# LayerNorm statistics in a two-stream decoder kernel: epsilon and the shift move from GpSimd to VectorE

### What does this kernel compute?

```python
def _layernorm(x, axis=-1, eps=1e-05):
    m = jnp.mean(x, axis=axis, keepdims=True)
    v = jnp.var(x, axis=axis, keepdims=True)
    return (x - m) / jnp.sqrt(v + eps)
```

### What does the change do?

VectorE adds epsilon at the end of `statistics`. GpSimd keeps the power alone. The negated mean is no longer stored: one VectorE instruction, `scalar_tensor_tensor`, forms (mean * -1) * rstd. It stands at the head of `normalise_high`, and for the second normalisation of the cross-attention in layer 1, which has no `normalise_high`, right behind `statistics` in the same step.

```diff
@@ -112,7 +112,7 @@
         self.v = self.arena.cut([P, self.V_ROWS, self.V_PITCH])
         self.kept = self.arena.at
         self.stats, self.mv = core.sb(f"stats{s}", [P, QUAD, 6]), core.sb(f"mv{s}", [P, QUAD, 2])
-        self.ve, self.lower, self.rstd, self.shift = (core.sb(f"{n}{s}", [P, QUAD]) for n in ("ve", "lower", "rstd", "shift"))
+        self.ve, self.rstd, self.shift = (core.sb(f"{n}{s}", [P, QUAD]) for n in ("ve", "rstd", "shift"))
         self.spare = core.sb(f"spare{s}", [P, 1])
         self.ctx_in = core.sb(f"ctx_in{s}", [NCTX, QUAD, C])
         self.gate_in = core.sb(f"gate_in{s}", [P, QUAD, NCTX])
@@ -157,16 +157,17 @@
         for b in range(QUAD):
             ins = dve.bn_aggr(self.mv[:, b, :], self.stats[:, b, :])
         ins.then_inc(self.sem["mean"], 1)
+        dve.wait_ge(self.sem["mean"], k + 1)
+        dve.tensor_scalar(self.ve[:], self.mv[:, :, 1], LN_EPS, None, ALU.add).then_inc(self.sem["ve"], 1)
 
     def roots(self, pool, k):
-        n = k + 1
-        pool.wait_ge(self.sem["mean"], n)
-        pool.tensor_scalar(self.ve[:], self.mv[:, :, 1], LN_EPS, None, ALU.add).then_inc(self.sem["ve"], 1)
-        pool.tensor_scalar(self.lower[:], self.mv[:, :, 0], -1.0, None, ALU.mult)
-        pool.wait_ge(self.sem["ve"], n)
+        pool.wait_ge(self.sem["ve"], k + 1)
         pool.tensor_tensor(self.rstd[:], self.ve[:], self.core.minus_half[:, 0:QUAD], ALU.pow).then_inc(self.sem["rstd"], 1)
-        pool.wait_ge(self.sem["rstd"], n)
-        pool.tensor_tensor(self.shift[:], self.lower[:], self.rstd[:], ALU.mult).then_inc(self.sem["shift"], 1)
+
+    def shifts(self, dve, k):
+        dve.wait_ge(self.sem["rstd"], k + 1)
+        dve.scalar_tensor_tensor(out=self.shift[:], in0=self.mv[:, :, 0], scalar=-1.0, in1=self.rstd[:], op0=ALU.mult,
+                                 op1=ALU.mult).then_inc(self.sem["shift"], 1)
 
     def normalise_low(self, act, k, source, out, n=QUAD // 2):
         act.wait_ge(self.sem["shift"], k + 1)
@@ -176,7 +177,7 @@
                 ins.then_inc(self.sem["xn"], 1)
 
     def normalise_high(self, dve, k, source, out):
-        dve.wait_ge(self.sem["rstd"], k + 1)
+        self.shifts(dve, k)
         for b in range(QUAD // 2, QUAD):
             ins = dve.tensor_scalar(out(b), source(b), self.mv[:, b, 0:1], self.rstd[:, b:b + 1], ALU.subtract, ALU.mult)
         ins.then_inc(self.sem["xn"], 1)
@@ -1424,6 +1425,7 @@
         yield
         dve.wait_ge(*sem["u1_ps"].reach())
         st.statistics(dve, k0 + 1, self_rows)
+        st.shifts(dve, k0 + 1)
         yield
 
         def scores(n):
```

### What does the profiler show before the change?

How to read it: one execution, slowest core, us unless ns; L and a number is a source line. 1 busy time by engine, 2 the same in 40 slices (tenths; PEclk the granted TensorE clock), 3 DMA queues, 4 the chain that set the end, 5 groups by cost and what they waited for, 6 DMA issues and landing times.

```text
span 406.6 us, 6267 instructions; the slowest of 8 cores (404.3 to 406.6 us)
## 1 busy us (share of the span) xinstructions
PE 285.9 (70%) x2251; PEld 202.2 (50%) x2253; DVE 260.7 (64%) x704; ACT 208.0 (51%) x411; POOL 124.0 (30%) x172
## 2 busy tenths in 40 slices
PE   0446789687999984344183848888956378998996
PEld 0425446464445552003142535655624167888996
DVE  2089968968599456999964526757273867653431
ACT  2033578962556574343235465645323246777872
POOL 7020244434157343244462552404251300000000
PEclk9987556987799999555586866898969589999999
DMA  7970000000000000000000000000019910000001
GB/s 188 261 123 0 2 2 2 2 1 2 0 2 2 2 2 0 1 0 0 1 2 0 1 0 2 0 2 2 0 25 245 290 62 1 2 2 1 2 0 54
DMA packets 13548, 13.02 MB, mean 32 GB/s; under 512 B 3942, under 2 KB 10830, under 8 KB 13390
## 3 DMA queue, kind: packets, MB, share of 16 engines
q1 hardware_dynamic: 13518, 12.62, 12.1%
HBM read 12.10 MB, written 0.52 MB: 31 GB/s over the span
## 4 chain that ended last, share of the span: by engine, by line
PE 44%; DVE 34%; ACT 9%; issue 5%; DMA 4%; POOL 2%; SPq 1%; ACTq 0%; DVEq 0%; POOLq 0%
PE psum L1559 7%; DMA in_rows<-in_rows_dram 4%; PE psum L1568 4%; PE psum L598 3%; PE psum L1244 2%; PE psum L580 2%; PE psum L188 2%; PE psum L1080 2%; PE psum L1312 2%; PE psum L1262 2%; DVE stats L153 2%; DVE arena L745 1%; PE psum L1611 1%; DVE arena L1024 1%; DVE arena L738 1%
## 5 line engine op out<-in xcount | busy, mean ns | idle before, releaser
L1559 PE MATMUL psum<-arena 128*128 128x152 f32 x256 | 42.7, 297 | 1.9 <-DVE arena L1792 1.8
L1792 DVE SCALAR_TENSOR_TENSOR arena<-psum,in_columns,arena 128x152 f32<-128x152 f32 x64 | 23.1, 373 | 24.6 <-ACT arena L1635 23.7
L1559 PEld LDWEIGHTS psum<-arena 128*128 128x128 f32 x256 | 35.9, 190 | 4.4 <-DVE arena L1792 4.1
L188 PE MATMUL psum<-in_const,arena 128*128 128x128 f32 x56 | 13.1, 378 | 28.0 <-DVE arena L181 14.3
L1635 ACT ACTIVATE arena<-psum,in_columns 128x152 f32<-128x152 f32 x64 | 24.6, 389 | 14.2 <-PE psum L1559 12.4
L707 POOL TENSOR_TENSOR arena<-arena,gate_in 128x616 f32<-128x616 f32 x16 | 21.8, 1385 | 24.8 <-ACT arena L662 24.6
L357 POOL TENSOR_SCALAR_AFFINE_SELECT arena<-arena 128x1024 f32<-128x1024 f32 x16 | 18.5, 1156 | 34.1 <-ACT arena L384 34.1
L672 ACT COPY arena<-psum 77x512 f32<-77x512 f32 x32 | 18.2, 579 | 18.4 <-PE psum L598 18.4
L1568 PE MATMUL psum<-arena 128*128 128x152 f32 x128 | 25.3, 298 | 2.6 <-ACT arena L1646 2.6
L174 ACT ACTIVATE arena<-x_resident,shift,rstd 128x128 f32<-128x128 f32 x24 | 10.5, 485 | 29.5 <-POOL shift L169 29.5
L188 PEld LDWEIGHTS psum<-in_const,arena 128*128 128x128 f32 x56 | 9.1, 194 | 32.1 <-DVE arena L181 14.6
(11 more groups left out here) (328 smaller groups left out, 760.8 us busy)
## 6 DMA issues: line engine op xcount, KB each, us to landing
arena<-in_L_ffn_w_c_fc_dram SPq DMA_DIRECT2D x8, 256.0 KB, 6.6
arena<-in_L_ffn_w_gate_dram SPq DMA_DIRECT2D x8, 256.0 KB, 6.3
arena<-in_L_ffn_w_c_proj_dram SPq DMA_DIRECT2D x8, 256.0 KB, 8.3
in_others<-in_others_dram SPq DMA_DIRECT2D x1, 1412.0 KB, 10.3
in_rows<-in_rows_dram SPq DMA_DIRECT2D x1, 837.0 KB, 17.7
arena<-in_rounded_dram SPq DMA_DIRECT2D x1, 768.0 KB, 19.0
mask_in<-in_mask_BxSxS_ik_dram SPq DMA_DIRECT2D x8, 77.0 KB, 7.7
in_const<-in_const_dram SPq DMA_DIRECT2D x1, 543.0 KB, 11.7
```

Of the source, the lines that this page charges most:

```text
L188: ins = pe.transpose(self.bank(bank)[:, b * P:(b + 1) * P], src[:, b, :], self.core.ident)
L1559: ins = pe.matmul(st.bank(self.HG + k % 2)[:, j * self.ALL:(j + 1) * self.ALL], w[:, e, f * P:(f + 1) * P], self.xt[:, e, :, :].rearrange( ...
L1792: dve.scalar_tensor_tensor(out=self.z[:, k % 2, :], in0=st.bank(self.HG + k % 2)[:, self.ALL:2 * self.ALL], scalar=self.bias(self.gate_at, ...
```

### How long did it take before?

| | before |
|---|---|
| time, median of 3 runs (lowest to highest) | 409.76 us (408.91 to 422.25) |
| the profiled execution's own time | 408.48 us |
| its span, slowest core (all cores) | 406.6 us (404.3 to 406.6) |
| PE / DVE / ACT / POOL busy | 285.9 / 260.7 / 208.0 / 124.0 us |
| chain of waits: PE / DVE / ACT / POOL | 44% / 34% / 9% / 2% of the span |
| POOL: L164 epsilon, L165 negated mean, x18 | 4.4 us, 4.5 us |
| POOL: L167 power, L169 shift, x18 | 18.8 us, 3.6 us |
| ScalarE idle until POOL's shift | 37.6 us in 12 waits |
| VectorE idle until POOL's power | 14.5 us in 10 waits |
| VectorE's smallest operation, a memset of 128x1, x18 | 59 ns each |

### Faster or slower?

New time over old: 1.083, so slower.

| | before | after |
|---|---|---|
| time, median of 4 runs (lowest to highest) | 409.79 us (408.91 to 422.25) | 444.43 us (443.15 to 445.25) |
| ratio after to before, 95% interval | | 1.083 (1.079 to 1.086) |
| spans of the profiled execution's 8 cores | 404.3 to 406.6 us | 408.3 to 442.7 us |
| cores over 430 us, all recorded executions | 0 of 152 | 11 of 48 |
| median span of the cores under 414 us | 405.1 us | 409.9 us |

The kernel became 8.3% slower. In some executions of several kernels here, the one before included, some cores run to about 417 to 425 us at a mean clock of 0.76 to 0.79; this disturbance is left out of the ratio above. The 405.1 us is the median over the seven executions of the kernel before that ran beside the first four experiments.

The account below looks back on a forecast made before the run. The prediction took the kernel, where the change acts, as bound by engine-to-engine chains, two streams partly filling each other's gaps; -2.2 + 1.4, about -0.8 us from 409.3, gave 408.4 us, range 405 to 411.5.

Parts of the forecast that it names:

- 2.2 us gained on the chains through GpSimd: Normalisations: 1.2 us from three powers on the longest path pieces, plus 1 us allowed for others that wait nearly as long.
- 1.4 us lost on VectorE: Two small added operations per normalisation, some six on the path, +0.9 us; VectorE standing for the power, +0.5 us.
- I take +0.5 us: Cross-attention's second normalisation: VectorE stands about 1.3 us for the power before going on, costing +0.5 us.
- The gain on the chain: From mean to ScalarE's start, about 1.45 us expected, so 0.4 us less for each normalisation on the path.
- The cost on VectorE: Two small operations more per normalisation, about 0.15 us with the wait between; some six on the path, +0.9 us.
- The way to the other side: Strongest way to a slower kernel: shifts waiting in VectorE's queue and the stall at 257 us carried over whole, 412 us.
- a late shift: Shift waits in VectorE's queue behind the other stream's work; some twelve late shifts of 0.2 us.
- a stall that carries over: VectorE's wait at 257 us, in cross-attention's second normalisation, carries over whole: +1.3 us.
- The chance of 0.03 for slower by over 2%: Whole kernel: chances 0.03 faster by over 2%, 0.94 within, 0.03 slower.

Follow-up runs that it names:

- the first four experiments: Changed kernel, layer 0 cross-attention put back: 412.7, 412.9 us undisturbed; layer 1 second normalisation put back: 439.25. Kernel before, only layer 0's changed: 408.6 to 439.4; epsilon twice: 409.2 to 439.4.

### Why was the prediction wrong?

The prediction summed operation times at a fixed clock: 2.2 us gained on the chains through GpSimd, 1.4 us lost on VectorE, 408.4 us in all (its terms give 408.5) within 405 to 411.5. The kernel took 444.4 us.

**The main cause** is a step that the sum left out: it put a change of TensorE's clock at nothing, and here the clock depends on when TensorE's work comes. VectorE's new epsilon, 0.17 us, in the normalisation of layer 0's cross-attention stands ahead of the mask and the score maxima, and the first score steps come 0.2 us later (the wait for VectorE grew from 0.94 to 1.16 us). In about a quarter of the cores (11 of 48 by their time, the two of them in the profile by their clock) the clock, having fallen to 1.2 GHz at 99 to 101 us, then stays there for 75 us, through a loop in which TensorE is busy all the time, instead of 3 to 10 us. Such a core needs 440 to 444 us instead of 410, and every execution had at least one. With this normalisation alone put back on GpSimd, no core of 40 did so, and the two executions with only ordinary cores took 412.7 and 412.9 us. With nothing but an extra 0.17 us operation of VectorE added there to the kernel before, it rose to 438.9 to 441.1 us in four of six executions, where no core of 152 of that kernel had been over 430. Two repeated products on TensorE behind the fall gave the clock back after 10.2 us and took the 440 us cores away (0 of 40). That the delay brings the long stretch is shown by these runs; why a fall of the clock at this place of the loop lasts 75 us stays open.

**"I take +0.5 us" for the stall in the second normalisation of layer 1's cross-attention.** The right place and the right wait, but a tenth of the size, since what the clock does behind it was left out. VectorE does wait there for the power (1.1 us), and the other stream's score reduction waits with it. But the clock then falls to half in two places where it had been full, 10.2 us from 257 us and 6.8 us from 332 us. With this normalisation alone put back, the cores without the long stretch went from 409.9 to 404.9 us: 5.0 us. Of these, 4.8 are lost before the next statistics, 25 us on, and at most 0.7 in the second place; how the 4.8 divide between the wait and the half clock behind it was not isolated.

**The gain on the chain**, 0.4 us for each normalisation, was there: 1.52 us instead of 1.94 from the end of the statistics to ScalarE's start near 221 us, where nothing else was in the way. Its sum of 2.2 us never showed. With the stall taken out, the cores stand at 404.9 us against 405.1, so gains and costs of the other normalisations cancel to within 0.2 us.

**The cost on VectorE** was too low for each operation. Epsilon took 0.17 us (once 1.06, beside a GpSimd multiplication), not 0.06 to 0.1, and the shift 0.16, not 0.1. In three of 18 normalisations the shift took 1.05 to 1.22 us, because GpSimd was in an operation of its own:

```profile
232.92 1.27 POOL L1131 TENSOR_TENSOR x_resident<-x_resident,in_rows 128x512 f32<-128x512 f32 x1
232.99 1.22 DVE L169 SCALAR_TENSOR_TENSOR shift<-mv,rstd 128x4 f32<-128x4 f32 x1 [1.13 <-POOL rstd L165]
```

(After, core 1.) The Trainium skill, "SBUF — State Buffer", section "SBUF: two separate sides", says that VectorE and GpSimd share a pair of ports under an exclusive lock, and that a VectorE operation with two inputs in SBUF waits out a GpSimd operation that reads SBUF and started first. The trace agrees: the shift ends 0.02 us behind GpSimd's addition.

**The way to the other side** was named as a late shift and a stall that carries over, 412 us. For the cores without the long stretch (408 to 416 us) that is the right size, in part by luck: late shifts were put at 0.2 us each, one came over 6 us behind its power (190.24 to 196.41 us), and together they cost nothing that shows (404.9 against 405.1), while the stall cost 5.0 us and not 1.3. And the step from "one core's path" to "the time" failed: the time is the slowest of eight, and the delay makes a rare outcome of one core a nearly sure one of the eight. The chance of 0.03 for slower by over 2% rested on durations alone.

The profile before held hints that were not read: the granted clock fell some ten times in each core, and between 94 and 107 us it was low for 3.4 us in one core, 6.8 in four, 10.2 in two and not at all in one, in one and the same program.

### What carries over to other kernels?

Where TensorE's granted clock alternates between its two levels at gaps in its work, a delay of 0.2 us on another engine just ahead of a loop that TensorE bounds can cost a hundred times its length. Look at the clock of every core, not only the slowest, and treat cores that differ in one program as a warning. An operation that is moved to the busier engine is paid at each place where that engine's next step feeds another stream; put a step that waits for another engine behind the other stream's ready work, not in front of it. When one core of eight decides, count cores over several executions.

### What did the runs show of the hardware?

- TensorE can be busy for 64.59 of 65.10 us and remain at 1.2 GHz, while the same loop in a neighbouring core, busy for 9.81 of 10 us, remains at 2.4 GHz. In six of the seven profiled cores with the long stretch the half clock ended 1.06 to 1.20 us into the eight matmuls of the output projection behind the first stream's score loop. The Trainium skill, "TensorE: Matmul & The Clock Gate", section "Part 1: The HAM clock gate (the "warmup" mystery)", says that the low clock is the resting state and that activity lifts it. The repeated products and this projection agree with that; the 65 us at half clock, with TensorE busy throughout by the profile, do not. What in TensorE's work makes the difference stays open.
- How long the half clock lasts went with where the clock falls in the score step, to a few tenths of a microsecond: a fall 0.34 to 0.46 us behind the step's first matmul lasted 75.1 us in all six profiled cores that had it, one at 0.77 us 3.4 us, and of twelve within 0.2 us of that matmul's start eleven lasted 10.2 us and one, 0.14 us behind it, 78.5 us. With two products repeated 7 us later, falls at 0.36 and 0.43 us lasted 10.2 us. The place of the fall itself was not set by an experiment.
- A VectorE operation on 128x4 took 0.16 us alone and 1.22 us beside a GpSimd addition.
- With the two products repeated, two cores of one execution ran at a granted clock of 0.81, or 0.5, from 233 to 391 us, while core 7 beside them had 1.00 or 0.5, and ended 9 to 10 us behind it.
